# Reordering the tail of a two-block metaformer kernel: gram pairs, the return to channels, the choice of an operation, and the output

## What was changed

TensorE runs two of tile 1's gram pairs, then tile 0's return, then the other three pairs, the token, and only then tile 1's values. Tile 1's return comes before tile 0's `widen`. The two spins ahead of tile 0's centring are gone, and of the two ahead of tile 1's one stays. VectorE takes all of tile 0's residuals before the gram masks 2 to 4 and the choice, and tile 1's residuals ahead of tile 0's `scale`. ScalarE copies tile 1's values before the inverse deviation of tile 0. In the feed-forward step each part of the second layer waits for the hidden parts that it reads or overwrites the bank of; VectorE finishes all its hidden parts inside the choice; and tile 1's output leaves in two pieces, of 384 and 192 columns.

```diff
@@ -284,7 +284,7 @@
             sem(n) for n in ("late_rdy", "next_rdy", "row_done", "token_rdy", "ctl_step", "ctrl_rdy", "fw1_ld", "fw2_ld",
                              "aw_ld", "step_end"))
         f1_done, relu_a, relu_v, z_done, fin_rdy = (per_tile(n) for n in ("f1_done", "relu_a", "relu_v", "z_done", "fin_rdy"))
-        waited = sem("waited")
+        waited, fin_part = sem("waited"), sem("fin_part")
         at_pe, at_dve, at_act = (sem(n) for n in ("at_pe", "at_dve", "at_act"))
 
 
@@ -391,10 +391,10 @@
                 sp.reg_load(cr, ctrl[0:1, 0:1])
 
             done = sp.snap(steps, min_val=0, max_val=NB_)
-            for t in range(T):
-                wait_for(sp, fin_rdy[t], done + 1)
-                sp.dma_start(out[t * TB:(t + 1) * TB].rearrange("b c h w -> (b c) (h w)"), y[:, t, :]).then_inc(out_st, 16)
-            sp.wait_ge(out_st, 16 * T)
+            for t, signal, cols in ((0, fin_rdy[0], slice(0, S)), (1, fin_part, slice(0, F1W[0])), (1, fin_rdy[1], slice(F1W[0], S))):
+                wait_for(sp, signal, done + 1)
+                sp.dma_start(out[t * TB:(t + 1) * TB].rearrange("b c h w -> (b c) (h w)")[:, cols], y[:, t, cols]).then_inc(out_st, 16)
+            sp.wait_ge(out_st, 16 * 3)
 
 
         @block.gpsimd
@@ -457,6 +457,8 @@
                 pool.wait_ge(h_rdy[t], 2)
                 pool.wait_ge(x3_rdy[t], NP)
                 nc.gpsimd.tensor_tensor(y[:, t, :], h[:, t, :], xs[3][:, t, :], ALU.add).then_inc(fin_rdy[t], 1)
+            pool.wait_ge(fin_rdy[1], 1)
+            pool.sem_inc(fin_part, 1)
 
 
         @block.tensor
@@ -825,20 +827,20 @@
             values_of(0, 1)
             mab_product(1)
             values_of(0, 2)
-            for k in range(4):
+            for k in range(2):
                 gram_pair(1, k)
             turn_back(0)
-            values_of(1, 0)
+            for k in range(2, 5):
+                gram_pair(1, k)
             pe.wait_ge(x3_rdy[0], 1)
             token_of(xs[3])
-            gram_pair(1, 4)
-            keep_clock(2, AB[0][0])
+            values_of(1, 0)
             centre(3, 0)
             values_of(1, 1)
+            values_of(1, 2)
             variance(3, 0)
-            values_of(1, 2)
+            turn_back(1)
             widen(3, 0)
-            turn_back(1)
 
             cr = pe.alloc_register("pe_code")
             pe.wait_ge(ctrl_rdy, 1)
@@ -848,7 +850,7 @@
             for r in (runs_a, runs_f, steps):
                 pe.reg_mov(r, 0)
 
-            keep_clock(2, AB[1][0])
+            keep_clock(1, AB[1][0])
             centre(3, 1)
             keep_clock(1, 7)
             variance(3, 1)
@@ -911,8 +913,8 @@
 
                         for k in range(2):
                             w = slice(F1W[0] * k, F1W[0] * k + F1W[k])
-                            wait_for(pe, relu_a[t], nf * 4 + 4)
-                            wait_for(pe, relu_v[t], nf * 4 + 4)
+                            wait_for(pe, relu_a[t], nf * 4 + 3 + k)
+                            wait_for(pe, relu_v[t], nf * 4 + 2 + 2 * k)
                             for j in range(TB):
                                 last = nc.tensor.matmul(PS[j * C:(j + 1) * C, BK[t][k], 0:F1W[k]], fw2[:, :], relu_h[:, t * TB + j, w],
                                                         start=True, stop=True)
@@ -1090,15 +1092,14 @@
             for k in range(NP):
                 u_copy(1, k)
             yv_copy(0, 2)
-            for k in range(4):
+            for k in range(5):
                 cval_copy(1, k)
             yv_copy(1, 0)
             squares(3, 0, 0)
             squares(3, 0, 1)
-            cval_copy(1, 4)
             yv_copy(1, 1)
+            yv_copy(1, 2)
             inverse_std(3, 0)
-            yv_copy(1, 2)
 
             runs_a, runs_f, steps, cr = (act.alloc_register(n) for n in ("act_a", "act_f", "act_steps", "act_code"))
             for r in (runs_a, runs_f, steps):
@@ -1354,19 +1355,19 @@
             gram_mask(0, 4)
             dve.wait_ge(code_st, 4)
             nc.vector.memset(late[:, :], 0.0).then_inc(late_rdy, 1)
-            for k in range(4):
+            for k in range(2):
                 gram_mask(1, k)
-            residual3(0, 0)
+            for i in range(NP):
+                residual3(0, i)
+            for k in range(2, 5):
+                gram_mask(1, k)
             choose(0, row_done, 1, PS[0:1, TOKEN_BANK, 0:NOPS])
             dve.sem_inc(step_end, 1)
-            residual3(0, 1)
-            residual3(0, 2)
-            gram_mask(1, 4)
             keep(3, 0, 0)
             keep(3, 0, 1)
-            scale(3, 0)
             for i in range(NP):
                 residual3(1, i)
+            scale(3, 0)
 
             runs_a, runs_f, steps, cr = (dve.alloc_register(n) for n in ("dve_a", "dve_f", "dve_steps", "dve_code"))
             for r in (runs_a, runs_f, steps):
@@ -1443,14 +1444,22 @@
                                                                ALU.add, ALU.add)
                         if k == 1:
                             added.then_inc(fin_rdy[t], 1)
+                        elif t == 1:
+                            added.then_inc(fin_part, 1)
 
                     wait_for(dve, fw1_ld, nf * 80 + 80)
                     for t in range(T):
                         for j in (2, 3):
                             relu(0, t, j)
-                    choose(dve.snap(steps, min_val=1, max_val=NB_), token_rdy, nf + 1, token[:, 0:NOPS], lambda k: relu(1, 0, 2 + k))
-                    for j in (2, 3):
-                        relu(1, 1, j)
+
+                    def beside(k):
+
+                        relu(1, 0, 2 + k)
+                        if k == 1:
+                            for j in (2, 3):
+                                relu(1, 1, j)
+
+                    choose(dve.snap(steps, min_val=1, max_val=NB_), token_rdy, nf + 1, token[:, 0:NOPS], beside)
                     wait_for(dve, fw2_ld, nf * 48 + 48)
                     for t in range(T):
                         dve.wait_ge(fin_rdy[t], 1)
@@ -1463,6 +1472,8 @@
                     for t in range(T):
                         wait_for(dve, h_rdy[t], (dve.snap(runs_a, min_val=0, max_val=NB_) + dve.snap(runs_f, min_val=0, max_val=NB_)) * 2 + 2)
                         nc.vector.tensor_tensor(y[:, t, :], h[:, t, :], xs[3][:, t, :], ALU.add).then_inc(fin_rdy[t], 1)
+                    wait_for(dve, fin_rdy[1], dve.snap(steps, min_val=1, max_val=NB_) + 1)
+                    dve.sem_inc(fin_part, 1)
                 for t in range(T):
                     wait_for(dve, h_rdy[t], (dve.snap(runs_a, min_val=0, max_val=NB_) + dve.snap(runs_f, min_val=0, max_val=NB_)) * 2 + 2)
                 dve.sem_inc(step_end, 1)
```

## The computation

```python
# third branch: patches of 9x9 positions, only 8x8 of each 3x3 set are inside the image
a = x @ Wa.T + ba; b = x @ Wb.T + bb; c = x @ Wc.T + bc
y = a @ (jnp.swapaxes(b, -1, -2) @ c) / r
x = x + y
# fourth branch: t = t + ffn(_ln_t(t)), over the 32 channels of each token
def step(h, p):                       # scanned over 33 blocks
    op = jnp.argmax(h[0, 0, :NOPS])   # one of 19 operations
    y = attention(h, op)
    h = jnp.where(p['am'][op], y, h)
    z = jax.nn.relu(h @ p['w1'][op] + p['b1'][op]) @ p['w2'][op] + p['b2'][op]
    h = jnp.where(p['fm'][op], z, h)
    return (h, None)
```

## Baseline

| | us |
|---|---|
| median of 3 runs | 127.41 (126.93 to 127.9) |
| the profiled execution's own time | 127.79 |
| its span | 126.0 |
| TensorE busy (matmul) | 113.2 (90%) |
| VectorE busy | 66.5 (53%) |
| ScalarE busy | 43.3 (34%) |
| GpSimd busy | 46.7 (37%) |
| mean granted TensorE clock | 0.982 |

### One profiled run, no edit

How to read it: one execution, slowest core, us unless ns; L and a number is a source line. 1 busy time by engine, 2 the same in 40 slices (tenths; PEclk the granted TensorE clock), 3 DMA queues, 4 the chain that set the end, 5 groups by cost and what they waited for, 6 DMA issues and landing times.

```text
span 126.0 us, 2261 instructions
## 1 busy us (share of the span) xinstructions
PE 113.2 (90%) x825; PEld 76.4 (61%) x825; DVE 66.5 (53%) x151; ACT 43.3 (34%) x107; POOL 46.7 (37%) x37
## 2 busy tenths in 40 slices
PE   6889979888989999999999998999999978997870
PEld 4546649585434557568879675849967846643530
DVE  0054997827896660583702405936612542546770
ACT  3354260051000040583740072253155416135622
POOL 8996976000596899999200000000000000404000
PEclk9999999999999999999999999999999999999778
DMA  3994000000000000000000000000000000000013
GB/s 111 362 343 52 0 5 0 5 0 0 3 0 0 0 0 5 0 3 0 0 0 0 5 0 0 0 0 5 0 0 0 0 0 21 11 0 3 5 68 122
DMA packets 3539, 3.55 MB, mean 28 GB/s; under 512 B 1990, under 2 KB 2758, under 8 KB 3528
## 3 DMA queue, kind: packets, MB, share of 16 engines
q1 hardware_dynamic: 3096, 2.90, 7.7%
q10 hardware_dynamic: 432, 0.51, 1.2%
HBM read 2.81 MB, written 0.59 MB: 27 GB/s over the span
## 4 chain that ended last, share of the span: by engine, by line
PE 79%; DVE 8%; ACT 6%; issue 3%; DVEq 1%; ACTq 0%
PE PS L474 9%; PE PS L539 8%; PE PS L553 6%; PE PS L514 5%; PE PS L671 5%; PE PS L508 4%; PE PS L488 4%; PE PS L530 3%; PE PS L657 3%; PE PS L647 3%; PE PS L681 3%; PE PS L917 3%; PE PS L588 2%; PE PS L751 2%; PE PS L579 2%
## 5 line engine op out<-in xcount | busy, mean ns | idle before, releaser
L459 POOL TENSOR_TENSOR y<-h,x 128x576 f32<-128x576 f32 x2 | 2.8, 1404 | 52.0 <-DVE h L1159 52.0
L474 PE MATMUL PS<-spin 128*128 128x288 f32 x46 | 16.1, 468 | 1.2 <-DVE spin L1288 1.2
L1187 DVE TENSOR_TENSOR prods<-PS,vpad 128x432 f32<-128x432 f32 x24 | 13.1, 601 | 2.7 <-PE PS L553 2.3
L959 ACT ACTIVATE sq<-PS 128x288 f32<-128x288 f32 x12 | 5.0, 412 | 27.2 <-PE PS L539 18.7
L434 POOL TENSOR_TENSOR prods<-prods 128x576 f32<-128x576 f32 x6 | 8.5, 1410 | 13.2 <-DVE prods L1187 13.2
L474 PEld LDWEIGHTS PS<-spin 128*128 128x128 f32 x46 | 8.6, 207 | 4.2 <-DVE spin L1288 1.2
L539 PE MATMUL PS<-prods,cst 128*128 128x288 f32 x36 | 10.6, 426 | 0.0
L553 PE MATMUL PS<-attn,wpk 32*128 32x432 f32 x48 | 8.9, 572 | 0.9 <-DVE prods L1187 0.4
L1152 DVE COPY xc<-PS 128x288 f32<-128x288 f32 x10 | 4.5, 458 | 8.8 <-ACT sq L959 8.7
L539 PEld LDWEIGHTS PS<-prods,cst 128*128 128x128 f32 x36 | 6.3, 189 | 4.7 <-issue 3.4
L1176 DVE TENSOR_TENSOR prods<-PS,kpad 128x576 f32<-128x576 f32 x12 | 8.2, 749 | 0.6 <-ACT q_sb L1033 0.6
(11 more groups left out here) (136 smaller groups left out, 204.4 us busy)
## 6 DMA issues: line engine op xcount, KB each, us to landing
wpk<-in_pack SPq DMA_DIRECT2D x1, 849.0 KB, 5.5
result<-y SPq DMA_DIRECT2D x2, 288.0 KB, 2.1
ew<-in_experts SPq DMA_DIRECT2D x2, 256.0 KB, 6.1
U<-in_values SPq DMA_DIRECT2D x2, 162.5 KB
x_in<-in_x SPq DMA_DIRECT2D x2, 144.0 KB, 2.8
x_in<-in_x ACTq DMA_DIRECT2D x1, 288.0 KB, 4.3
qkv_bd<-in_qkv SPq DMA_DIRECT2D x1, 192.0 KB, 3.8
cst<-in_first ACTq DMA_DIRECT2D x1, 128.0 KB, 3.1
```

Of the source, the lines that this page charges most:

```text
L474: nc.tensor.matmul(PS[:, bank, 0:HS], spin[:, 0:P], spin[:, :], start=True, stop=True)
L1187: nc.vector.tensor_tensor(prods[:, t, m * TRI:(m + 1) * TRI, q * QS:(q + 1) * QS].rearrange("p n (r c) -> p n r c", c=WW), PS[:, 4 + q, 0: ...
```

## Forecast, written ahead of the run

The prediction took TensorE's waits for VectorE ahead of both centrings, filled with spins, as the main removable time. Its sum was 127.4 - 2.3 (front part) - 0.4 (second layer) - 0.1 (output) = 124.6 us, range 123.8 to 126.0.

## Timing with the edit

Change in run time: -3.3%.

The changed kernel takes 123.74 us (median of 10 executions) against 127.84 us for the kernel before on the same chip: 4.1 us less, a ratio of 0.967 with an interval of 0.964 to 0.970.

What follows compares the result with a forecast made beforehand.

Steps and rivals of the forecast that it cites:

- the clock: Second layer: granted clock 0.59, near its lower level of 1.2 GHz; taken only as the strongest way to a slower time.
- The base of 127.4: Whole kernel before the change: the time in us from which the forecast subtracted its gains.
- its term in the sum: Order ahead of the feed-forward step: 1.85 us at tile 0, 0.8 at tile 1, 0.3 given back; 2.3 us gained.
- The spins as the sign of removable time: Ahead of tile 0's centring: real work removes 1.13 us of spin and 0.72 us idle, 1.85 us.
- Tile 1's centring and the 0.3 us given back: Ahead of tile 1's centring: residuals before scaling, one spin fewer, 0.8 us gained; 0.3 us returned for new short waits.
- The second layer's wait of 0.38 us: Feed-forward step: second layer no longer waits for its last rectified half, 0.38 us gained.
- The output: End of the span: last piece a third as wide, 0.1 us gained of 3.0 us, mostly fixed.
- The slower case of the forecast: Clock falls before tile 1's centring, stretching matmuls through the second layer by up to 4 us; about 128.8 us, slower chance 0.04.

## Afterwards

### Why the prediction was wrong, and where it was right

**The outcome and its main cause.** The change brings 4.1 us: 127.84 to 123.74. The main cause is the order of work ahead of the feed-forward step. It took 2.8 us out between tile 1's first gram pair and the first layer (17.77 us before, 14.98 after), and the new order alone, with step and output as before, took 124.14 and 124.29 us where the kernel before with its clock up took 126.93. The forecast was 124.6 us with a range from 123.8 to 126.0, a gain of 2.8 from 127.4. The measured time lies 0.06 us below that range. The gain was missed by 1.3 us, because two terms were too small (0.5 and 0.15) and one, the clock, was missing (0.7). The base of 127.4 was 0.4 us under the 127.84 measured with the result, which hid a part of this. That the order alone measured 2.8 us, the number forecast for the whole, is chance: its term in the sum was 2.3.

**The spins as the sign of removable time: right.** The forecast read the two spins (TensorE multiplying zeros) and the idle time behind them as waits for VectorE that real work could fill. TensorE reached tile 0's centring 1.77 us earlier, against 1.85 forecast. From tile 1's squares to the first layer it is 3.85 us before and 3.89 after, so that chain was only moved, as forecast.

**Tile 1's centring and the 0.3 us given back: mis-sized.** The forecast gave 0.8 us for this part and took 0.3 off for new short waits. Measured, the stretch between the two tiles' squares fell by 1.06 us (6.17 to 5.11). No new wait came that cost anything: tile 0's widening fills the time in which VectorE adds tile 1's residuals. And the sum did not count a wait of 0.34 us of TensorE for ScalarE ahead of that widening, which tile 1's return now fills. Together that is 0.5 us of the miss.

**The second layer's wait of 0.38 us: the size nearly right, the waits not all seen.** With the clock up on both sides, the stretch from the first layer to the last result is 8.49 us with the old waits and 8.15 and 8.02 in two traces of the changed kernel, so 0.34 to 0.47 us. The start of VectorE's first result hardly moves against the first layer (6.32 us with the old waits, 6.36 and 6.23 with the new), as forecast. What goes is the pause of 0.30 us between tile 0's results and tile 1's, because TensorE no longer waits 0.53 us for VectorE between the tiles. The forecast did not know that wait, as the trace with the slow clock does not show it. The other part of the edit, all of VectorE's hidden parts inside the choice, is worth 0.08 us in the trace (8.10 against 8.02).

**The output: mis-sized.** Two pieces were put at 0.1 us, by way of a narrower last piece. From the last result to the end of the span there are 3.12 us with one piece and 2.86 with two, 0.26 us. The last data packet does not leave earlier with two pieces (1.89 us after the last result, against 1.83); the gain lies behind it, and its cause is open.

**The clock: the step that failed.** The forecast saw the granted clock of 0.59 in the second layer, and used it only as a way for the time to get worse. The sum took that low clock as part of the changed kernel as well, so a second layer at full clock stood in it at nothing. It is an event of an execution: by the mean clock, the kernel before had it in 10 of 17 undisturbed executions on one chip, in 6 of 8 on a second and in 2 of 9 on a third, and the changed kernel in none of 12. The second layer took 3.49 us with it and 2.15 without. What it costs is shown by the kernel before with two small multiplications of zeros where TensorE stands idle for the token: the clock stayed up in all 11 executions, and with the first layer at the same time the span was 125.3 instead of 126.0 us, 0.7 us less. By the times of whole executions it costs 1.0 to 1.2 us. The slower case of the forecast, up to 4 us more, did not come; added to 124.6 it would have given 128.6 and not 128.8 us.

The sum as measured in the traces: 2.8 (order) + 0.35 (second layer's waits) + 0.25 (output) + 0.7 (clock) = 4.1 us.

**What stays open.** Why the fall is rarer after the change. In the kernel before the idle time at the token is needed for it, since filling it removed the fall, but the changed kernel has that same idle time (0.59 us before the second part of the first layer, in both traces) and kept its clock. The new order alone had the fall in 1 of 4 executions and the step's edits alone in 3 of 10. These counts are too small to say more than that neither alone rules it out.

### What to carry to other kernels

Before an idle or filled wait is priced, look at whether the clock in that stretch is the same in other executions: a stretch at the lower clock both inflates matmuls and hides waits between engines that show once it is gone. Spins on TensorE can be waits in disguise, and they with the idle time beside them are the most that a reordering can win: here 1.77 of 1.85 us came ahead of tile 0's centring, and 1.06 of 1.81 us (0.34 and 0.23 idle, 1.24 spun) ahead of tile 1's. Where one engine's list holds both a side task and results that another engine waits for, put those results first, and let each consumer wait only for the part it reads.

### What the runs showed of the hardware that was not expected

The granted clock fell from 1.0 to 0.5 in the kernel before about 118.0 us into the execution and came back at about 121.4, after TensorE had stood idle 0.59 us for the token some 1.5 us earlier. 0.68 us of zeros in that place kept it up in 11 of 11 executions. The Trainium skill, TensorE: Matmul & The Clock Gate, in its section on a second HAM failure mode (HAM is its name for what watches TensorE and gates its clock), tells of a kernel that cycles through PSUM banks, where short idle times between groups of matmuls make the clock swing between its two levels. The runs here agree in so far as filling one idle time of 0.59 us kept the clock up.

One chip showed the fall in 2 of 9 undisturbed executions of the same kernel and another in 6 of 8, at nearly the same time otherwise (126.93 and 127.0 us without it).
